# Moving the epsilon additions of four norms from VectorE to GpSimd, with a new order of steps in each batch slot

### What does this kernel compute?

```python
def _ln(v, w, b, eps=1e-05):
    m = v.mean(-1, keepdims=True)
    va = ((v - m) ** 2).mean(-1, keepdims=True)
    return (v - m) / jnp.sqrt(va + eps) * w + b
...
x = x + _L0_attn_ref(_layernorm(x, axis=-1), ...)   # the gated block: y * silu(x_inner @ W_g + b_g) @ W_out + b_out, then _ln
x = x + _L0_ffn_ref(_layernorm(x, axis=-1), ...)
...
# in _L0_ffn_ref
xn = layer_norm(x, g1, b1)
scores = jnp.einsum('bhqd,bhkd->bhqk', q, k) / np.sqrt(dk)
attn = jax.nn.softmax(scores, axis=-1)
o = jnp.einsum('bhqk,bhkd->bhqd', attn, v)
...
xn2 = layer_norm(x, g2, b2)
topv, topi = jax.lax.top_k(xf @ Wg, TOP_K)
h = jax.nn.relu(jnp.einsum('td,edh->teh', xf, W1))
y = jnp.einsum('teh,ehd->ted', h, W2)
return x + moe
```

### What was edited?

The five additions that put epsilon on the variances (one instruction each for the first, second and fourth norm, two for the third) go from VectorE to GpSimd, directly or a few steps ahead of the powers there. Where VectorE's moments waited until the addition had read their tile, they now wait until the power is done. The steps of one slot are moved on all five engines. Part of that is only where the slot is cut: `centred_fourth(at(-1))` at the end of a slot and `centred_fourth(at(-2))` at the start of the next are neighbours. The rest are moves by one to four places. The first and the last slots are written out as lists of their own (`head`, `tail`), left out below but for their first lines. The initial fills of the four `k_stack` tiles go from VectorE to GpSimd.

```diff
 
...
+            def head():
+                next_x(Batch(2))
+                next_x(Batch(3))
+                stack_high(Batch(0))
+                stack_low(Batch(0))
+                stack_mid(Batch(0))
...
             def slot(at):
-                shift(at(0), 0)
-                mix_down(at(-3))
-                mix_up(at(-3))
+                stack_high(at(2))
+                store(at(-4))
                 shift(at(0), 1)
-                next_x(at(5))
-                store(at(-4))
-                stack_high(at(2))
+                stack_low(at(2))
                 stack_mid(at(2))
-                stack_low(at(2))
+                shift(at(1), 0)
+                next_x(at(6))
+                mix_down(at(-2))
+                mix_up(at(-2))
...
+            def set_keys(k):
+                eng.memset(k_stack[k][:, :, :].bitcast(F32), TWO_ONES).then_inc(s_set, 1)
...
+            def epsilon_first(b):
+                if not b:
+                    return
+                eng.wait_ge(mv1_ok.sem, mv1_ok.at(b))
+                if b.past(1):
+                    eng.wait_ge(rstd1_ok.sem, rstd1_ok.at(b.ago(1)))
+                eng.tensor_scalar(ve1[:, :], mv1[:, :, 1], EPS, None, ALU.add).then_inc(ve1_ok.sem, 1)
 
...
                 eng.tensor_scalar(sg[:, f, :], th[:, f, :], 0.5, 0.5, ALU.mult, ALU.add).then_inc(sg_ok.sem, 1)
-                if b.n == 0 and f == FB - 1:
...
+                eng.tensor_scalar(ve3[:, 0, :], mv3[:, k, :, 1], EPS, None, ALU.add).then_inc(ve3_ok.sem, 1)
+                eng.tensor_scalar(ve3[:, 1, :], mv3[:, k, :, 1], 1.0 + EPS, EPS * EPS, ALU.mult, ALU.add)\
+                   .then_inc(ve3_ok.sem, 1)
+
...
+            def head():
+                set_keys(0)
+                set_keys(1)
+                set_keys(2)
+                set_keys(3)
+                epsilon_first(Batch(0))
+                rstd_first(Batch(0))
...
             def slot(at):
-                part_low(at(1))
                 sigmoid(at(3), 0)
                 sigmoid(at(3), 1)
+                epsilon_third(at(2))
                 rstd_third(at(2))
                 shift_third(at(2))
                 mixed(at(-4), 0)
                 mixed(at(-4), 1)
+                epsilon_fourth(at(-2))
+                residual(at(1))
+                epsilon_second(at(3))
                 rstd_fourth(at(-2))
-                residual(at(1))
                 rstd_second(at(3))
                 normed(at(3))
+                epsilon_first(at(4))
                 rstd_first(at(4))
+                without_high(at(2))
                 shift_first(at(4))
                 both_sums(at(-2))
-                without_high(at(2))
                 weighed(at(3))
                 x_biased(at(4))
                 first_sum(at(3))
                 L_biased(at(4))
-
+                part_low(at(2))
...
             def slot(at):
+                hidden(at(-3), 2)
+                nT_copy(at(2))
+                mix_copy(at(-3))
+                exponential(at(-1), 6)
+                biased_qk(at(2))
+                exponential(at(-1), 7)
+                part_high(at(2))
+                values(at(2))
...
                 LT_copy(at(4))
                 part_mid(at(2))
                 hidden(at(-2), 0)
+                keep(at(2))
                 onT_copy(at(-1))
                 tangents(at(4))
                 exponential(at(0), 3)
                 scaled_third(at(2))
+                exponential(at(0), 4)
                 gap_power(at(-2))
-                exponential(at(0), 4)
                 centred_third(at(3))
                 exponential(at(0), 5)
+                weighed_copy(at(0), 0)
                 max_high(at(1), 0)
-                weighed_copy(at(0), 0)
-                hidden(at(-2), 2)
-                nT_copy(at(3))
-                keep(at(2))
-                mix_copy(at(-2))
-                exponential(at(0), 6)
-                biased_qk(at(3))
-                exponential(at(0), 7)
-                part_high(at(3))
-                values(at(3))
-
...
@@ -914,11 +1303,14 @@
                 folded(eng.tensor_copy(w_inT[:, :, :].rearrange("p j n -> p (j n)"), bank_a[:, 0:DIN]))
                 assert steps[0] == FOLD_TURNED
 
-            def fold_mix():
+            def fold_z():
                 eng.wait_ge(s_fold_p, 2)
                 folded(eng.tensor_copy(w_z[:, :], bank_d[:, 0:DIN]))
-                for k in range(4):
-                    eng.memset(k_stack[k][:, :, :].bitcast(F32), TWO_ONES).then_inc(s_set, 1)
+
+            def set_queries(k):
+                eng.memset(q_stack[k][:, :, :].bitcast(U32), 0).then_inc(s_set, 1)
...
-
-                if b.past(1):
-                    eng.wait_ge(read.sem, read.at(b.ago(1)))
-                eng.wait_ge(mv_ok.sem, mv_ok.at(b))
-                eng.tensor_scalar(ve[:, :], mv[:, :, 1], EPS, None, ALU.add).then_inc(ok.sem, 1)
-
             def maxima(b, j):
...
+                    eng.wait_ge(rstd1_ok.sem, rstd1_ok.at(b.ago(1)))
                     eng.wait_ge(L_ok.sem, L_ok.at(b.ago(1)))
...
-            for k in range(4):
-                eng.memset(q_stack[k][:, :, :].bitcast(U32), 0).then_inc(s_set, 1)
-            fold_turned()
+            def head():
+                set_queries(0)
+                set_queries(1)
+                set_queries(2)
...
             def slot(at):
+                maxima(at(0), 6)
+                stats_first(at(4))
+                moments_first(at(4), 0)
+                moments_first(at(4), 1)
+                maxima(at(0), 7)
+                result(at(-4))
+                centred_fourth(at(-2))
                 maxima(at(1), 0)
                 max_low(at(0), 1)
                 maxima(at(1), 1)
@@ -1273,65 +1741,183 @@
                 maxima(at(1), 2)
                 stats_third(at(3))
                 tops(at(-2))
+                tops_at(at(-2), 0)
                 moments_third(at(3), 0)
+                tops_at(at(-2), 1)
                 moments_third(at(3), 1)
-                tops_at(at(-2), 0)
-                epsilon_third(at(3))
                 maxima(at(1), 3)
+                gated(at(4), 0)
                 gaps(at(-2))
-                gated(at(4), 0)
                 gated(at(4), 1)
-                tops_at(at(-2), 1)
                 maxima(at(1), 4)
                 second_sum(at(-1))
+                stats_fourth(at(-1))
                 mixing_sum(at(4))
                 maxima(at(1), 5)
                 tops_float(at(-2))
                 denominator(at(-2))
-                stats_fourth(at(-1))
+                moments_fourth(at(-1), 0)
                 first_share(at(-2))
                 picks(at(-2))
                 second_share(at(-2))
-                moments_fourth(at(-1), 0)
+                max_low(at(1), 0)
                 picks_weighed(at(-2))
                 moments_fourth(at(-1), 1)
                 mix_sum(at(-2))
-                epsilon_fourth(at(-1))
                 stats_second(at(4))
-                max_low(at(1), 0)
                 moments_second(at(4), 0)
                 moments_second(at(4), 1)
-                maxima(at(1), 6)
-                epsilon_second(at(4))
-                centred_fourth(at(-1))
-                maxima(at(1), 7)
-                stats_first(at(5))
-                moments_first(at(5), 0)
-                moments_first(at(5), 1)
-                result(at(-3))
-                epsilon_first(at(5))
...
             def slot(at):
-                scores_to_weigh(at(0), 0)
-                scores_to_reduce(at(1), 0)
-                weigh(at(-1), 3)
                 turn_max(at(0), 1)
...
                 turn_max(at(1), 0)
                 weigh(at(0), 1)
                 turn_third(at(3))
+                scores_to_weigh(at(0), 6)
                 scores_to_reduce(at(1), 6)
-                scores_to_weigh(at(0), 6)
                 weigh(at(0), 2)
                 turn_mix(at(-2))
                 queries_keys(at(3))
                 expert_out(at(-3), 0)
+                scores_to_reduce(at(1), 7)
                 scores_to_weigh(at(0), 7)
-                scores_to_reduce(at(1), 7)
+                expert_out(at(-3), 1)
                 value_rows(at(3))
-                expert_out(at(-3), 1)
-
+                scores_to_weigh(at(1), 0)
+                scores_to_reduce(at(2), 0)
+                weigh(at(0), 3)
```

More of the change, by code:

```diff
@@ L312, in build @@
         o_out = count("o_out", 16)
-        FIRST, LAST = -6, B + 6
+        FIRST, LAST = 2, B - 3
         def slots(slot):
@@ L354, in next_x @@
             def next_x(b):
-                if b and b.past(2):
+                if b:
                     load_x(b)
@@ L426, in store @@
                    .then_inc(o_out.sem, 16)
+            def head():
[4 more added lines that the diff above has]
+                stack_mid(Batch(0))
+                next_x(Batch(4))
+                stack_high(Batch(1))
+                stack_low(Batch(1))
+                stack_mid(Batch(1))
```

(310 more changed lines are left out.)

529 lines of the change are left out of this document (490 added, 39 removed).

### Where does the old version spend its time?

The page is one execution under the profiler, slowest core; times in us unless marked ns, Lnnn a source line. Parts: engine busy times, 40 slices in busy tenths (PEclk is TensorE's granted clock), DMA queues, the critical chain, the costliest instruction groups (busy, mean ns, idle before and its releaser), DMA issues.

```text
span 707.1 us, 19858 instructions
## 1 busy us (share of the span) xinstructions
PE 648.1 (92%) x6272; PEld 423.4 (60%) x6272; DVE 590.4 (84%) x1822; ACT 554.8 (78%) x1153; POOL 502.3 (71%) x718
## 2 busy tenths in 40 slices
PE   5667889999999999999999999999999999999865
PEld 3443445666666666666666666666666666665554
DVE  5537799999999999999999999999999999888432
ACT  1154789889889888888889889888888888887721
POOL 4685576888877777778778877777778788632322
PEclk9996899999999999999999999999999999999998
DMA  4021222333333332322333333333323333331121
GB/s 108 8 54 45 54 55 56 84 92 88 88 86 82 85 83 77 91 77 78 93 92 93 80 86 81 85 84 78 93 72 83 92 93 81 81 84 48 41 75 47
DMA packets 98345, 53.95 MB, mean 76 GB/s; under 512 B 13760, under 2 KB 98240, under 8 KB 98240
## 3 DMA queue, kind: packets, MB, share of 16 engines
q1 hardware_dynamic: 98240, 52.67, 28.6%
HBM read 22.49 MB, written 4.46 MB: 38 GB/s over the span
## 4 chain that ended last, share of the span: by engine, by line
PE 47%; DVE 20%; POOL 16%; issue 11%; DMA 2%; ACT 2%; SPq 1%; POOLq 0%; DVEq 0%; ACTq 0%
DVE neg_max L990 11%; PE bank_o L1423 11%; PE bank_m L1367 7%; PE bank_s L1384 5%; PE bank_d L1585 5%; POOL rest L606 4%; PE bank_a L1495 4%; PE bank_a L1516 4%; POOL rstd L495 3%; POOL x L576 3%; POOL aw L564 3%; DVE stats L971 3%; PE bank_c L1458 3%; DVE ve L1095 2%; PE bank_d L1563 2%
## 5 line engine op out<-in xcount | busy, mean ns | idle before, releaser
L990 DVE TENSOR_REDUCE neg_max<-bank_m 128x4 f32<-128x1024 f32 x256 | 310.0, 1211 | 35.5 <-PE bank_m L1367 31.7
L693 ACT ACTIVATE probs<-bank_s 128x1024 f32<-128x1024 f32 x256 | 262.1, 1024 | 44.3 <-PE bank_s L1384 44.1
L1423 PE MATMUL bank_o<-probs,v_one 128*32 128x256 f32 x2048 | 137.9, 387 | 0.2
L1367 PE MATMUL bank_m<-k_stack,q_stack 62*128 62x256 bf16 x1024 | 101.2, 276 | 13.7 <-DVE neg_max L990 13.7
L657 POOL TENSOR_TENSOR hidw<-hid,mix_wide 128x512 f32<-128x512 f32 x64 | 79.9, 1268 | 34.8 <-DMA mix_wide<-mix_dram 34.8
L1384 PE MATMUL bank_s<-q_stack,k_stack 64*128 64x256 bf16 x1024 | 100.0, 273 | 4.2 <-ACT probs L693 4.1
L1423 PEld LDWEIGHTS bank_o<-probs,v_one 128*32 128x32 f32 x2048 | 53.8, 109 | 46.8 <-issue 21.2
L635 POOL TENSOR_TENSOR rstd<-ve,minus_half 128x2 f32<-128x2 f32 x32 | 22.8, 711 | 79.8 <-DVE ve L982 79.8
L1585 PE MATMUL bank_d<-w,hidw 128*128 128x128 f32 x512 | 72.1, 288 | 5.9 <-POOL hidw L657 3.6
L1585 PEld LDWEIGHTS bank_d<-w,hidw 128*128 128x128 f32 x512 | 68.2, 203 | 8.9 <-POOL hidw L657 3.8
L1563 PE MATMUL bank_d<-n4T,w_1s 128*128 128x256 f32 x256 | 69.7, 395 | 2.3 <-ACT hid L835 1.6
(11 more groups left out here) (126 smaller groups left out, 1324.9 us busy)
## 6 DMA issues: line engine op xcount, KB each, us to landing
mix_wide<-mix_dram SPq DMA_DIRECT2D x64, 256.0 KB, 3.9
q_stack<-parts SPq DMA_DIRECT2D x192, 64.0 KB, 2.1
k_stack<-parts SPq DMA_DIRECT2D x192, 64.0 KB, 2.1
xin<-in_L_attn_x_dram SPq DMA_DIRECT2D x32, 128.0 KB, 2.1
out_dram<-ob SPq DMA_DIRECT2D x32, 128.0 KB, 2.1
q_stack<-max_hi SPq DMA_DIRECT2D x64, 4.0 KB
q_stack<-max_lo SPq DMA_DIRECT2D x64, 4.0 KB
w<-in_L_ffn_W_dram SPq DMA_DIRECT2D x2, 256.0 KB, 3.2
```

The source lines that it names most:

```text
L693: eng.activation(probs[:, 2 * j % P_RING:2 * j % P_RING + 2, :, :].rearrange("p e t n -> p (e t n)"), bank_s[:, :], ACT.Exp).then_inc(p_ok ...
L990: eng.tensor_reduce(neg_max[:, b.turnof(2), j // 4, :, j % 4, :], bank_m[:, :].rearrange("p (g t n) -> p g t n", g=2, t=TT), AX_X, ALU.max ...
L1367: ins = eng.matmul(bank_m[:, (TT * g + t) * N:(TT * g + t + 1) * N], q_stack[k][rows, j, t * P:(t + 1) * P], k_stack[k][rows, j, :], start ...
L1423: ins = eng.matmul(bank_o[32 * j:32 * (j + 1), u * N:(u + 1) * N], v_one[:, k, t, PAIRS * rows + PAIR_ORDER[at], :], probs[:, (2 * at + ro ...
```

### What were the times without the change?

| what | value |
|---|---|
| time, median of 3 runs (lowest to highest) | 711.02 us (710.38 to 711.87) |
| time of the profiled execution, its span | 708.9 us, 707.1 us |
| TensorE matmul busy | 648.1 us (92% of the span) |
| VectorE busy | 590.4 us (84%) |
| ScalarE busy | 554.8 us (78%) |
| GpSimd busy | 502.3 us (71%) |
| granted TensorE clock, mean | 0.978 |

### What did the forecast say?

TensorE was taken to set the pace, busy 98.30 of 100 us in the filled pipeline. 0.2 us won in 27 filled slots, nothing in head and tail: 711.0 - 5.4 = 705.6 us, range 699 to 712 us.

### Faster or slower?

Run time went down by 0.77%.

The kernel after took 705.09 us (median of 4 runs, 704.90 to 705.53) against 710.70 us before (4 runs, 709.17 to 711.87). The ratio is 0.9923 with a 95% interval of 0.9903 to 0.9943, so it is faster by 0.8%. Its profiled execution took 705.53 us, with a span of 703.7 us.

A forecast was written before the change was run, and what follows sets the result against it.

The forecast's parts named there:

- Less work on VectorE as the gain: Filled slots: five additions leave VectorE, 1.76 us a batch, its busy time falling from 92.48 to about 83 of 100 us.
- The 1.76 us: Cost of the five additions on VectorE per batch, from 27.5, 15.5 and 13.2 us over 32 batches.
- The size per slot: Filled slots: 0.2 us won in each of 27, most of the 0.24 us TensorE's score matmuls wait for maxima.
- the ring: Waits through VectorE and GpSimd: first norm's moments, power, remainder, first sum, third norm's statistics; 9.2 us over 21 slots.
- The head and tail at zero: Head and tail, 67 us: dependent steps kept, additions change engine but not number, so nothing counted.
- The new order as a help: Filled slots: first norm's statistics start between the last two maxima, loosening the ring; no size of its own.
- GpSimd as the new pace: Filled slots: GpSimd's additions, in front of powers, remainder and first sum, slow the ring; chance of slower 0.16.
- The prediction's way to 719 us: GpSimd becomes the pace of the ring: 0.3 us more a slot in 28 slots; chance of slower 0.16.

The follow-up runs named there:

- the filled tail: The kernel after with 14 extra matmuls, their results unused, in the gaps of TensorE's list behind the last maxima: 700.74 us.

### Why the direction was right and the sum only by luck

**The main cause.** The kernel gained because the third norm's two epsilon additions left their place between that norm's statistics and VectorE's fourth row maximum. Those statistics wait for GpSimd's sum of the first residual. The two additions behind them were stalled beside GpSimd (859 and 413 ns, where the other norms' additions take 161 ns). The fourth maximum, for which TensorE waited once in every slot, began 2.08 us behind the statistics, and 1.09 us behind them once the pair stood after it; TensorE's waits for maxima (5.1 us in 200 to 600 us) were then gone. With only these two additions moved to GpSimd, and nothing else changed, the kernel took 700.45 us against 710.40; with them left on VectorE and put one place later, behind the fourth maximum, 700.19 us against 709.57. In both the filled slot went from 19.32 to 18.97 or 18.98 us, the value of the full change. A step of work need not be taken off an engine to be taken off the path.

**Less work on VectorE as the gain: right about the wait, not about the load.** The prediction held that five additions leave VectorE and that GpSimd has room for them. With the five additions moved and the order of before kept, the kernel took 699.10 us. In the full change they cost GpSimd 191 to 228 ns each, a little less than the 266 ns assumed, and its busy time in the filled slots rose from 81.26 to 85.89 of 100 us, near the 88 forecast. VectorE fell to 88.5, not to 83: per slot it is busy for 16.8 us instead of 17.9, about 1.0 us less and not 1.76. The 1.76 us add up durations that overlap with those of the neighbouring instructions: without its additions, VectorE was busy for 16.6 us of a slot already before, so that they filled only 1.25 us. The remaining 0.2 us came back because other instructions of its list got a little longer (the eight row maxima from 1209 to 1218 ns, the eight aggregates from 166 to 172 ns, a cast from 156 to 255 ns); that a busier GpSimd is the reason is argued, not shown. It changed nothing, since VectorE now waits for TensorE. Nor was it the load that counted: with only the third norm's pair moved to GpSimd, VectorE was still busy for 92.33 of 100 us, where it had been busy for 92.48, and the slot was as short as after the full change.

**The size per slot: too small.** The prediction took 0.2 us a slot, most of the 0.24 us of waits that TensorE's matmuls show for the maxima. Measured were 0.35 us: 463.66 us for 24 slots before, 455.22 after. TensorE's whole idle time had been 0.33 us a slot, which the prediction read from the same rows and then did not use. Here the waits listed under one name were a lower bound: with the ring open TensorE's other small gaps closed too, and it was busy for 99.59 of 100 us instead of 98.30. The 24 slots alone gave 8.4 us, where 5.4 us were forecast for 27.

**The head and tail at zero: the step that failed.** The prediction counted nothing for them, as their dependent steps stay the same. In the profiles the stretch from batch 28 to the last exponential grew by 1.1 us, and the one from there to the end by 4.0 us. The latter is the clock: it stood at 0.50 from 675 to 700 us, where before it read 0.82 to 1.00 from 675 to 690 us. That is the lower of its two levels (1.2 GHz), and TensorE had been busy for only 2.08 of the 5 us ahead of the fall. For the matmuls of this last stretch TensorE was busy for 24.5 us instead of 20.8. With 14 unused matmuls in the gaps of this tail the last stretch took 34.79 us instead of 38.99, and the kernel 700.74 us instead of 705.09. The Trainium skill says in "TensorE: Matmul & The Clock Gate", section "HAM oscillation — how this bites in real kernels", that waits between bursts of matmuls send the array back to its slow clock; the fall behind a thin stretch, and the mean clock of 0.88 with filler instead of 0.65, agree with that. The 1.1 us ahead of it are not the clock, which stood at 1.00 there: this stretch took 66.03 to 66.34 us in the three kernels with the new lists and 64.93 to 64.95 us in the five with the old ones, so they belong to the new lists. Which of their moves costs them stays open.

**The new order as a help: wrong.** The prediction credited the earlier statistics of the first norm with loosening the ring through VectorE and GpSimd. With the new order alone, the additions back on VectorE, the kernel took 718.40 us against 710.40, slower by 1.2%. The wait of the third norm's statistics for GpSimd's sum (9.2 us in 200 to 600 us before) did vanish there. But the fourth norm's centring, which the order puts in front of the first maximum, took 716 ns a piece instead of 356, and TensorE waited for that maximum instead of the fourth, for 5.9 us instead of 5.1. With the additions gone the order does no harm in the filled slots (18.97 us with it or without it), but it costs 6.0 us in all (705.09 against 699.10 us). By the two profiles that is 1.2 us up to batch 4, 1.1 us from batch 28 to the last exponential, and 3.9 us behind that, mostly the clock. The 1.1 us came back in every profile. The 1.2 us did not: batch 4 began at 143.46 and 141.86 us in two kernels with the new head, and at 142.27 and 143.38 us in two with the old head and the additions moved. So no cost of the head is shown.

**GpSimd as the new pace: did not come.** The prediction's way to 719 us had GpSimd hold up the ring. The filled slot is 18.97 or 18.98 us with two, with five and with none of the additions on GpSimd (that last with the pair one place later), and TensorE is busy for 99.6 of 100 us in each, so TensorE sets it.

So the forecast of 705.6 us met the measured 705.09 us because errors cancelled: 3 us too little in the slots, and 5 us left out of the tail. That leaves 3.4 us between the two profiled executions; the medians lie 5.6 us apart, as the profiled execution of the kernel before was a quick one, so part of the match is the spread of single executions. What stays open is how much of the main effect is the place of the pair and how much its stall. Behind the fourth maximum the pair took 326 and 156 ns, and in front of it 859 and 413. Only the run with the new order alone has it in front and hardly stalled (278 and 156 ns): the fourth maximum began 1.6 us behind the statistics, and TensorE did not wait for it. That speaks for the stall, but the statistics did not wait for GpSimd there either, and TensorE was held up elsewhere; a pair in front without a stall in the old order was not tried.

### What carries over to other kernels?

Where two engines close a ring with the one that sets the pace, look for the small steps between the wait and the result that the pace-setter needs, and first try to put them behind that result in the list: here one swapped line gave 9.4 us. Try a reordering and a change of engines apart, since the order cost 6 us that the total hid. Look at the granted clock of the last stretches before a tail is called unchanged.

### What did the runs show of the hardware?

VectorE's tiny addition was held up until GpSimd's instruction beside it had ended. From the timeline before (start us, us):

```profile
381.74 1.17 POOL L615 TENSOR_TENSOR parts<-rest,parts 128x512 bf16<-128x512 f32 x1
...
382.00 0.93 DVE L1094 TENSOR_SCALAR ve<-mv 128x2 f32<-128x2 f32 x1
```

GpSimd's instruction ends at 382.91 us and VectorE's at 382.93 us, for two elements a partition. The Trainium skill, "SBUF — State Buffer", section "Who interferes with whom", says that a `tensor_scalar` of VectorE in a mode with two ports and a GpSimd instruction exclude each other for the whole instruction; the two ends 0.02 us apart agree with it. In which mode the addition ran no trace shows. In the filled slots this first addition of the pair mostly took about 920 ns and ended 0.02 to 0.03 us behind that instruction of GpSimd; the second took 460 ns and ended as far behind GpSimd's next one (`sg`). The other three additions took 161 ns. What a tiny instruction costs here depended on where it met GpSimd, and so on its place in the list.

The clock also differed in the head between two kernels with the same head (mean 0.81 in the first 50 us with the filled tail, 1.00 in the kernel after), and batch 4 began 1.6 us apart, earlier in the one with the lower clock. A difference of that size in the head of one profile is not to be ascribed to a change.
